# Three order changes in a two-layer attention and expert kernel: weight splits, scatters, gathers

## The chip, the cores and the metric

The kernel runs on one core of one Trainium2 chip. The metric is the device time of one execution in microseconds (us), the median over several executions. A second source is one profiled execution, from which all rows of the trace below come.

## The reference, cut to what matters

The input x has 16 x 256 = 4096 tokens of 256 numbers. Two layers follow each other, each an attention and a feed-forward part, each with a residual addition:

```python
x = x + xattn0(layernorm(x), ctx, mask)         # 16 heads of 16, 256 keys per batch row
h = layernorm(x)
logits = h @ router_w + router_b                # 16 experts
topv, topi = top_k(logits, 4)                   # 4 experts per token
gu = einsum('th,ehf->tef', h, gate_up) + gate_up_bias
act = (clip(up) + 1) * gate * sigmoid(1.702 * gate)
x = x + sum over the 4 experts of softmax(topv) * (act @ down + down_bias)
x = x + xattn1(layernorm(x), ctx)               # the same width, attention over the batch axis
x = x + (silu(x @ wg.T) * (x @ wu.T)) @ wd.T    # on layernorm(x), width 768
```

## The kernel before, in words

The program has four stages in a row: attention of layer 0, the routed experts, attention of layer 1, the last feed-forward. The change touches the two attention stages, which share one function, `attention`. It is called with `routing` for layer 0 (it also computes the router) and with `adding` for layer 1 (its input is the sum of x and of four expert rows per token, which are fetched by index).

Each attention works on 16 units of 256 tokens and is a software pipeline written out by hand: `run_units(step)` runs `step(u)` on every engine for u from -5 to the end, and one iteration u works on several units at once. Within an iteration, TensorE (PE), ScalarE (ACT) and VectorE (DVE) go through 16 steps k, one per head. In iteration u the scores and their row maxima are those of unit u+2 (`ps_s`, L917, maxima at L735), the transposed scores and exponentials those of unit u (`ps_t`, L882, exponentials at L465), and the projections Q, K, V are those of unit u+3. Layer 0 uses u = -5 to 19, layer 1 u = -5 to 16. Each engine runs its own instructions in program order and waits on semaphores, and so does each DMA queue. The iterations before 0 fill the pipeline; the running loop is where all parts are alive.

At the turn from one iteration to the next, these lines matter:

- `L917`, k = 0: the first score matmul of unit u+2 waits until the Q and K rows of that unit have been copied into place by nine DMAs on SP's queue (L318 and L324, called the stack here). The last six leave when K of that unit is done at step k = 10.
- `L935`, k = 1: PE transposes row maxima into `ps_a`, and must wait until DVE has weighed the last result out of `ps_a` (L622, at DVE's k = 0, behind the first maximum).
- At the end of an iteration ACT runs `expert_high(e)` (L491, L492) and DVE `expert_low(e)` (L709) for the experts that `EXPERTS_AT` lists for this u. They split the f32 weights of one expert in `ro_raw` into two f16 parts in `ro_wexp`; the low part needs the high part. The raw weights (768 KB, two buffers) are loaded by ACT's DMA queue at k = 8. The first eight experts are split in this stage; the other eight share their space with the stacked Q and K, and are split in the expert stage.
- In iteration -3 the DVE runs `mask_flag` behind that split; PE waits for its result (`any_masked`, L611) before it branches into the loop.

GpSimd (POOL) runs, per iteration: the second norm's small operations for unit u-2 (L416 to L422), on which ACT waits at k = 9 (L473); the context's split for unit u+4 (L427, L429); four scatters of unit u-4 (L408, `scatter(n, q)`, which write token numbers into a table in memory by an indirect DMA); the first norm's small operations for unit u+4 (L391 to L397) and a sum (L400), on which ACT waits at k = 13; the low part of the rows of unit u-2 (L447); and the other four scatters of unit u-4. In layer 1 there are no scatters; there POOL fetches the expert rows of unit u+5 with eight indirect DMAs (L384, `gather`) ahead of the first norm of unit u+4. Only in iteration -4 they come behind the norm of unit 0. `constants()` sets some tiles once, in layer 1 only `l_v` (L366), behind the first gather.

Of the kernel before, what the change touches and what calls it, by code (L numbers as in the profile page):

```python
# [26 lines left out]
QT = UNIT // P  # L27
# [12 lines left out]
EARLY = 8  # L40
# [42 lines left out]
def attention(nc, tag, bank, x_in, x_out, ctx_t, w, masks, query_rows, key_rows, rows=None, route=None, unused=None, feed=None):  # L83
# [4 lines left out]
    with ExitStack() as ctx:  # L88
# [4 lines left out]
        routing = route is not None  # L93
# [139 lines left out]
            counters["dve"] += [stats2_done, mv2_done, logits_done, best_done, where_done, hot_done, took_done, ranked, prod_done, posf_done, pos_done, acc_done]  # L233
            counters["pool"] += [var2_done, rstd2_done, minus_done, shift2_done, xlo2_done]

        EXPERTS_AT = {-3: (0,), -2: (1, 2), -1: (3, 4), 0: (5, 6), 1: (7,)} if routing else {}
        ITERATIONS = range(-5, UNITS + (4 if routing else 1))

        def run_units(step, first=-5):
# [4 lines left out]
        def live(n):  # L244
            return 0 <= n < UNITS
# [20 lines left out]
        with nc.Block() as block:  # L266
# [84 lines left out]
            def _(pool):  # L351
# [26 lines left out]
                def gather(n):  # L378
                    if adding and live(n):
                        pool.wait_ge(added, c1 + 8 * (n - 1))  # L380
                        pool.wait_ge(tables_loaded, 32)
                        for q in range(QT):
                            for k in range(K):
                                nc.gpsimd.indirect_dma_start(picked[:, n % 2, q, k], None, y_rows,  # L384
                                                             bass.IndirectOffsetOnAxis(ap=slots[:, n * QT + q, k:k + 1], axis=0)).then_inc(picked_up[n % 2], 16)
# [16 lines left out]
                def scatter(n, q):  # L402
                    pool.wait_ge(pos_done, c1 + n + 1)
                    pool.wait_ge(gp, 13)
                    pool.wait_ge(table_set, 16)
                    t = n * QT + q
                    for k in range(TOP):
                        nc.gpsimd.indirect_dma_start(route.table, bass.IndirectOffsetOnAxis(ap=route.pos[:, t, k:k + 1], axis=0),  # L408
                                                     token_id[:, t:t + 1], None).then_inc(scattered, 16)

                def step(u):
                    n = u - 2
                    if routing and live(n):
                        pool.wait_ge(mv2_done, c1 + 2 * n + 2)
                        pool.wait_ge(xn2_done, c1 + 2 * n)
                        nc.gpsimd.tensor_scalar(rstd2[:], mv2[:, :, 1], EPS, None, ALU.add).then_inc(var2_done, 1)  # L416
                        nc.gpsimd.tensor_scalar(shift2[:], mv2[:, :, 0], -1.0, None, ALU.mult).then_inc(minus_done, 1)
                        pool.wait_ge(var2_done, c1 + n + 1)
                        nc.gpsimd.tensor_tensor(rstd2[:], rstd2[:], half[:], ALU.pow).then_inc(rstd2_done, 1)
                        pool.wait_ge(minus_done, c1 + n + 1)  # L420
                        pool.wait_ge(rstd2_done, c1 + n + 1)
                        nc.gpsimd.tensor_tensor(shift2[:], shift2[:], rstd2[:], ALU.mult).then_inc(shift2_done, 1)  # L422
                    n = u + 4
                    if live(n):
                        pool.wait_ge(ctx_loaded[n % 2], 16 * (n // 2 + 1))
                        pool.wait_ge(v_done, c1 + n - 1)
                        nc.gpsimd.tensor_copy(chi[:, n % 2], cin[:, n % 2]).then_inc(chi_done, 1)  # L427
                        pool.wait_ge(chi_done, c1 + n + 1)
                        nc.gpsimd.tensor_tensor(clo[:, n % 2], cin[:, n % 2], chi[:, n % 2], ALU.subtract).then_inc(clo_done, 1)  # L429
                    if routing and live(u - 4):  # L430
                        scatter(u - 4, 0)
                    if u > -5:
                        if u > -4:
                            gather(u + 5)
                        first_norm(u + 4)
                        if u == -4:
                            gather(u + 5)
                            if routing:
                                constants()
                    else:  # L440
                        gather(u + 5)
                        if not routing:
                            constants()
                    n = u - 2
                    if routing and live(n):
                        pool.wait_ge(xhi2_done, c1 + n + 1)
                        nc.gpsimd.tensor_tensor(xh[:, n % 2, :, 1], xn2[:], xh[:, n % 2, :, 0], ALU.subtract).then_inc(xlo2_done, 1)  # L447
                    if routing and live(u - 4):
                        scatter(u - 4, 1)

                run_units(step)
                if unused is not None:
# [3 lines left out]
            def _(act):  # L456
                start(act, counters["act"])

                def step(u):
# [49 lines left out]
                    for k in range(H):  # L509
                        if routing and k == 13 and live(u - 2):  # L510
                            turned(u - 2)
                        if live(u):
                            if routing and u == 0 and k == 0:
                                act.wait_ge(table_set, 16)
                            exps(k)
                        if routing and k == 9 and live(u - 2):
                            norm_again(u - 2)
                        if routing and k == 11 and live(u - 2):
                            norm_high(u - 2)
                        if k == 1 and live(u + 3):  # L520
                            act.wait_ge(xt_done, c1 + u + 4)
                            act.wait_ge(q_done, c1 + u + 3)
                            nc.scalar.copy(xhi[:], ps_b[:]).then_inc(xhi_done, 1)
                        if k == 2 and live(u + 1):
                            act.wait_ge(mtr_done, c1 + u + 2)
                            if u + 1:
                                act.wait_ge(m_stacked, 32 * (u + 1))
                            nc.scalar.activation(mt[:, 0, :], ps_a[0:H, 0, :], ACT.Copy, scale=1.0 / MSTEP).then_inc(mh_done, 1)
                        if k == 2 and live(u - 1):
                            numerators(u - 1, 1)  # L530
                        if k == 6 and live(u + 3):
                            project_high(u + 3, 0, q_done, ps_b, bq, qs_stacked, qh_done)
                        if k == 9 and live(u - 1):
                            act.wait_ge(at_done, c1 + u)
                            act.wait_ge(wo_done, c1 + u - 1)
                            nc.scalar.copy(ahi[:], ps_a[:]).then_inc(ahi_done, 1)
                        if k == 10 and live(u + 3):
                            project_high(u + 3, 2, k_done, ps_b, bk, ks_stacked, kh_done)
                        if k == 11 and live(u):
                            numerators(u, 0)  # L540
                        n = u + 4
                        if k == 13 and live(n):
                            act.wait_ge(shift_done, c1 + n + 1)
                            act.wait_ge(xt_done, c1 + n)
                            for q in range(QT):
                                nc.scalar.activation(xn[:, q], xin[:, n % XB, q], ACT.Identity, bias=shift[:, q:q + 1], scale=rstd[:, q:q + 1]).then_inc(xn_done, 1)  # L546
                        n = u + 3
                        if k == 14 and live(n):
                            act.wait_ge(v_done, c1 + n + 1)
                            act.wait_ge(pv_done, c1 + 4 * (n - KQ + 1))  # L550
                            act.wait_ge(gp, 6)
                            nc.scalar.activation(v1[:, n % KQ, :, :, 0:DH], ps_b[:].rearrange("p q (h d) -> p q h d", d=DH),
                                                 ACT.Copy, scale=1.0 / WS).then_inc(v1_done, 1)
                        if routing and u == -4 and k == 15:
                            act.wait_ge(w_low, 4)
                            act.wait_ge(flagged, 2)
                            for e in range(2):
                                route.load_expert(act, e, e_loaded[e])
                        if k == 8:
                            for e in EXPERTS_AT.get(u, ()) + ((EARLY, EARLY + 1) if routing and u == 3 else ()):  # L560
                                if e >= 2:
                                    act.wait_ge(e_low, 2 * (e - 1))
                                    route.load_expert(act, e, e_loaded[e % 2])
# [1278 lines left out]
```

## Time and profile before

| what | value |
|---|---|
| median of three executions | 1487.99 us (1485.45 to 1493.13) |
| profiled execution, its own time | 1475.79 us |
| its span, first to last instruction | 1473.9 us |
| PE busy | 1153.6 us, 78% of the span |
| DVE busy | 972.4 us, 66% |
| POOL busy | 825.2 us, 56% |
| ACT busy | 741.7 us, 50% |
| mean granted clock of PE | 0.92 of full speed |

Busy time is summed over the span, so it mixes stages that have different limits; matmuls are pipelined, and a busy PE is not one at its peak. The stages in this execution: attention of layer 0 from 0 to 477 us, the experts to 912, attention of layer 1 to about 1303, the last feed-forward to the end. The granted clock is either full speed (2.4 GHz) or half of it (1.2 GHz); a value between them is a mean over a stretch.

### The profile page before, as it was taken

Reading aid. Unit: us, or ns where it says so; the run is one execution under the profiler, and the core shown is the slowest. Engines: PE = TensorE matmul, PEld = TensorE weight load, DVE = VectorE, ACT = ScalarE, POOL = GpSimd, SP = SyncE. Lnnn points to the kernel's source line nnn. Section 1 sums busy time; section 2 is a strip of 40 time slices with the busy share of each in tenths; the row PEclk is TensorE's granted clock in tenths of the full one; section 3 lists DMA queues with packets and bytes.
Section 4 is the critical chain, followed back from the end, with each engine's and each line's share of the span. In section 5 each row is a group of like instructions: output and inputs, shape, how many; then the busy total and the mean of one; then the engine's idle time right before and its main releaser. Section 6 shows DMA issues by size and latency. Waiting matters only on the chain. (4 is left out here: it accounts for less than half of the span.)

```text
span 1473.9 us, 34906 instructions
## 1 busy us (share of the span) xinstructions
PE 1153.6 (78%) x11011; PEld 871.1 (59%) x11012; DVE 972.4 (66%) x2207; ACT 741.7 (50%) x1455; POOL 825.2 (56%) x983
## 2 busy tenths in 40 slices
PE   3788999999860478899999996137887888849997
PEld 2456666666540366789998885125666666625554
DVE  4878878888630477566668894446777887426652
ACT  2367667676650255455555553114555666624442
POOL 5213366766576566577767772677667772005442
PEclk9889999999985699899999999577999999979999
DMA  6533442321110146543333342654475542122221
GB/s 181 123 94 99 123 91 73 91 80 51 43 41 8 49 143 155 84 124 114 114 114 110 100 115 72 144 137 123 131 202 141 140 131 64 42 72 72 86 71 58
DMA packets 138997, 147.59 MB, mean 100 GB/s; under 512 B 39848, under 2 KB 114648, under 8 KB 138840
## 3 DMA queue, kind: packets, MB, share of 16 engines
q1 hardware_dynamic: 112144, 95.45, 22.9%
q0 software_dynamic: 17920, 37.84, 11.1%
q10 hardware_dynamic: 8800, 12.59, 3.1%
q8 instruction: 77, 1.26, 0.4%
q14 instruction: 56, 0.46, 0.2%
HBM read 81.82 MB, written 38.40 MB: 82 GB/s over the span
## 5 line engine op out<-in xcount | busy, mean ns | idle before, releaser
L465 ACT ACTIVATE l_pt<-l_ps_t 128x512 f32<-128x512 f32 (+1 forms) x512 | 242.8, 492 | 222.0 <-PE l_ps_t L882 214.3
L735 DVE TENSOR_REDUCE l_mx<-l_ps_s 128x2 f32<-128x512 f32 (+1 forms) x512 | 275.6, 549 | 106.5 <-PE l_ps_s L917 103.2
L1371 PE MATMUL cp_ps_g<-cp_xt,ro_wexp 128*128 128x256 f16 x1920 | 228.9, 277 | 27.0 <-ACT cp_xt L1311 17.1
L1371 PEld LDWEIGHTS cp_ps_g<-cp_xt,ro_wexp 128*128 x1920 | 185.6, 99 | 56.2 <-issue 32.8
L1229 POOL DMA_INDIRECT cp_rows<-moe_rows,cp_now x160 | 163.9, 1025 | 93.9 <-POOL cp_now L1224 66.1
L384 POOL DMA_INDIRECT l_picked<-expert_rows,l_slots x128 | 142.0, 1110 | 38.6 <-issue 37.2
L408 POOL DMA_INDIRECT row_tokens<-l_token_id,ro_pos x128 | 125.8, 983 | 42.4 <-issue 42.3
L1287 DVE TENSOR_SCALAR cp_gate<-cp_ps_g,ex_g_bias 128x256 f32<-128x256 f32 x160 | 69.9, 478 | 89.7 <-PE cp_ps_g L1371 89.7
L917 PE MATMUL l_ps_s<-ro_wexp 96*128 96x256 f16 x512 | 103.3, 287 | 25.1 <-issue 8.1
L1320 ACT CAST cp_a_hi<-cp_act_f 128x512 f16<-128x512 f32 x80 | 49.4, 618 | 142.1 <-DVE cp_act_f L1296 140.5
L1234 POOL TENSOR_TENSOR cp_a_lo<-cp_act_f,cp_a_hi 128x512 f16<-128x512 f32 x80 | 95.8, 1197 | 35.8 <-ACT cp_a_hi L1320 34.6
L1386 PE MATMUL cp_ps_y<-ro_wexp,cp_a_hi 128*128 x640 | 114.1, 273 | 0.0
L917 PE MATMUL l_ps_s<-l_ks,l_qs 104*128 104x128 f16 x512 | 74.7, 234 | 38.4 <-DMA l_ks<-l_nat 27.8
L400 POOL TENSOR_TENSOR l_xin<-l_xin,l_bo 128x512 f32<-128x512 f32 x32 | 40.9, 1279 | 113.8 <-ACT l_xn L546 110.4
L882 PE MATMUL l_ps_t<-ro_wexp 100*128 100x256 f16 x512 | 99.1, 276 | 3.6 <-ACT l_pt L465 3.2
L1550 POOL TENSOR_TENSOR ff_hlo<-ff_hf,ff_hhi 128x512 f16<-128x512 f32 x48 | 56.2, 1177 | 81.3 <-ACT ff_hhi L1579 81.3
L1311 ACT COPY cp_xt<-cp_ps_x 128x1024 f16<-128x1024 f16 x80 | 80.3, 1004 | 17.0 <-PE cp_ps_x L1356 16.7
L1386 PE MATMUL cp_ps_y<-ro_wexp,cp_a_lo 128*128 x320 | 87.2, 273 | 0.0
L1291 DVE SCALAR_TENSOR_TENSOR cp_up<-cp_up,cp_gate 128x512 f32<-128x512 f32 x80 | 83.8, 1048 | 2.8
L832 PE MATMUL l_ps_b<-l_chi,l_wk 128*128 128x256 f16 x256 | 56.5, 288 | 23.2 <-DVE l_nat L631 23.2
L882 PE MATMUL l_ps_t<-l_qs,l_ks 108*128 108x128 f16 x512 | 71.1, 227 | 2.9 <-ACT l_pt L465 1.5
L917 PEld LDWEIGHTS l_ps_s<-ro_wexp 96*128 96x128 f16 x512 | 46.7, 102 | 45.1 <-issue 21.5
(246 smaller groups left out, 2835.5 us busy)
## 6 DMA issues: line engine op xcount, KB each, us to landing
expert_rows<-cp_yout SPq DMA_DIRECT2D x80, 256.0 KB
l_cin<-in_ctxT SPq DMA_DIRECT2D x32, 256.0 KB
x<-l_yout SPq DMA_DIRECT2D x64, 128.0 KB
ro_wexp<-l_nat SPq DMA_DIRECT2D x48, 128.0 KB
ro_wexp<-l_nat SPq DMA_DIRECT2D x96, 64.0 KB
l_qs<-l_nat SPq DMA_DIRECT2D x48, 128.0 KB
l_ks<-l_nat SPq DMA_DIRECT2D x96, 64.0 KB
ro_raw<-in_gate_up ACTq DMA_DIRECT2D x10, 512.0 KB, 4.7
```

Source lines behind the costliest of these rows:

```text
L384: nc.gpsimd.indirect_dma_start(picked[:, n % 2, q, k], None, y_rows, bass.IndirectOffsetOnAxis(ap=slots[:, n * QT + q, k:k + 1], axis=0)). ...
L408: nc.gpsimd.indirect_dma_start(route.table, bass.IndirectOffsetOnAxis(ap=route.pos[:, t, k:k + 1], axis=0), token_id[:, t:t + 1], None).th ...
L465: nc.scalar.activation(pt[:, h % 8], ps_t[:, at % 2, :, 0:span], ACT.Exp).then_inc(exp_done, 1)
L735: nc.vector.reduce_max(mx[:, n % 2, :, 8 * (k % 2) + k // 2], ps_s[:, at % 2, :, 0:span], AX_X).then_inc(max_done, 1)
L882: last = nc.tensor.matmul(ps_t[:, at % 2, kt, 0:span], ks[0:rows_t, u % KQ, key_head, kt * P:kt * P + P], qs[0:rows_t, u % KQ, h // 2, see ...
L917: last = nc.tensor.matmul(ps_s[:, at % 2, q, 0:span], qs[0:rows_s, n % KQ, h // 2, q * P:q * P + P], ks[0:rows_s, n % KQ, key_head, seen], ...
L1229: nc.gpsimd.indirect_dma_start(rows[:, n, h], None, route.rows_dram[:, :], bass.IndirectOffsetOnAxis(ap=now[:, n, h:h + 1], axis=0)).then_ ...
L1234: nc.gpsimd.tensor_tensor(a_lo[:, b], act_f[:, b], a_hi[:, b], ALU.subtract).then_inc(alo_done, 1)
L1291: nc.vector.scalar_tensor_tensor(up[:, b], up[:, b], (1 + LIMIT) * WS, gate[:, b], ALU.min, ALU.mult).then_inc(upg_done, 1)
L1311: nc.scalar.copy(xt[:, 1 - b], ps_x[:, 1 - b]).then_inc(xt_copied, 1)
L1371: last = nc.tensor.matmul(ps_g[:, b, m], route.wexp[:, bass.ds(e, 1), cols:cols + P].rearrange("p o n -> p (o n)"), xt[:, b, part, c], sta ...
L1386: last = nc.tensor.matmul(ps_y[:, b, h], a[:, b, c, h * P:h * P + P], route.wexp[:, bass.ds(e, 1), cols:cols + D].rearrange("p o n -> p (o ...
```

## The change

Three edits, all in `attention`:

1. The splits of the first eight experts, one or two per iteration from -3 to 1 before, go one per iteration into iterations 1 to 8: expert 0 at the end of iteration 1, expert 7 at the end of iteration 8. Their loads move with them (experts 0 and 1 are still loaded in iteration -4, expert e from 2 on at k = 8 of iteration e+1), and the loads of experts 8 and 9 move from iteration 3 to 10.
2. In layer 0, a unit's eight scatters are issued together at the end of iteration u for unit u-3, where before four went ahead of the first norm and four behind the low part, both for unit u-4.
3. In layer 1, iteration -4 issues the gather of unit 1 and then the constants ahead of the first norm of unit 0; before, the constants came in iteration -5 and this gather behind the norm.

```diff
-        EXPERTS_AT = {-3: (0,), -2: (1, 2), -1: (3, 4), 0: (5, 6), 1: (7,)} if routing else {}
+        EXPERTS_AT = {u: (u - 1,) for u in range(1, EARLY + 1)} if routing else {}
...
-                    if routing and live(u - 4):
-                        scatter(u - 4, 0)
-                    if u > -5:
-                        if u > -4:
-                            gather(u + 5)
+                    if routing:
                         first_norm(u + 4)
                         if u == -4:
-                            gather(u + 5)
-                            if routing:
-                                constants()
+                            constants()
                     else:
                         gather(u + 5)
-                        if not routing:
+                        if u == -4:
                             constants()
+                        first_norm(u + 4)
...
-                    if routing and live(u - 4):
-                        scatter(u - 4, 1)
+                    if routing and live(u - 3):
+                        for q in range(QT):
+                            scatter(u - 3, q)
...
-                            for e in EXPERTS_AT.get(u, ()) + ((EARLY, EARLY + 1) if routing and u == 3 else ()):
+                            for e in EXPERTS_AT.get(u, ()) + ((EARLY, EARLY + 1) if routing and u == EARLY + 2 else ()):
```

## Rows read from the trace of the kernel before

**Rows 1.** Stretch: us, busy PE, PEld, DVE, ACT, POOL, clock, DMA share, GB/s.

```profile
105.20:375.00 269.80, 246.76 (x2485) 178.37 (x2484) 220.38 (x566) 186.29 (x374) 147.44 (x207) 1.00 0.34 86
```

**Rows 2.** Timeline of PE, two turns: start, us, what [idle before <-releaser].

```profile
120.32 0.38 PE L882 MATMUL l_ps_t<-ro_wexp 100*128 100x256 f16 x2
...
122.46 0.38 PE L917 MATMUL l_ps_s<-ro_wexp 96*128 96x256 f16 x2 [1.31 <-issue]
...
125.83 0.38 PE L935 MATMUL l_ps_a<-l_ident,l_mx 128*16 128x128 f32 x2 [1.11 <-DVE l_an L622]
...
144.32 0.39 PE L882 MATMUL l_ps_t<-ro_wexp 100*128 100x256 f16 x2
...
147.18 0.39 PE L935 MATMUL l_ps_a<-l_ident,l_mx 128*16 128x128 f32 x2
```

**Rows 3.** Timeline of DVE at the first of these two turns.

```profile
122.93 1.83 DVE L709 SCALAR_TENSOR_TENSOR ro_wexp<-ro_raw,ro_wexp 128x1024 f16<-128x1024 f32 x2 [0.98 <-ACT ro_wexp L492]
```

**Rows 4.** Timeline of PE at two later turns of the running loop.

```profile
167.69 0.38 PE L917 MATMUL l_ps_s<-ro_wexp 96*128 96x256 f16 x2 [0.35 <-issue]
...
259.95 0.38 PE L917 MATMUL l_ps_s<-ro_wexp 96*128 96x256 f16 x2 [0.62 <-issue]
...
262.14 0.39 PE L935 MATMUL l_ps_a<-l_ident,l_mx 128*16 128x128 f32 x2
```

**Rows 5.** Timeline of PE and DVE at turns while the pipeline fills.

```profile
35.38 0.58 PE L917 MATMUL l_ps_s<-ro_wexp 96*128 96x256 f16 x2 [5.03 <-DVE l_any_masked L611]
...
54.02 0.59 PE L917 MATMUL l_ps_s<-ro_wexp 96*128 96x256 f16 x2 [2.95 <-DMA ro_wexp<-l_nat]
...
97.47 0.38 PE L917 MATMUL l_ps_s<-ro_wexp 96*128 96x256 f16 x2 [2.17 <-issue]
...
101.72 0.58 PE L935 MATMUL l_ps_a<-l_ident,l_mx 128*16 128x128 f32 x2 [0.87 <-DVE l_an L622]
...
52.67 3.56 DVE L709 SCALAR_TENSOR_TENSOR ro_wexp<-ro_raw,ro_wexp 128x1024 f16<-128x1024 f32 x4 [0.58 <-ACT ro_wexp L492]
```

**Rows 6.** Timeline of SP's DMA queue: the last six copies of three stacks.

```profile
26.55 3.76 SPq L324 DMA_DIRECT2D ro_wexp<-l_nat  x6
...
47.55 4.56 SPq L324 DMA_DIRECT2D ro_wexp<-l_nat  x6
...
89.78 4.14 SPq L324 DMA_DIRECT2D ro_wexp<-l_nat  x6
```

**Rows 7.** Busy time of a stretch; timeline of PE, first Q product.

```profile
98.40:105.00 6.60, 5.73 (x35) 3.13 (x34) 6.08 (x11) 3.79 (x9) 0.00 (x0) 0.50 0.02 6
...
105.34 0.27 PE L832 MATMUL l_ps_b<-l_xhi,l_wq 128*128 128x256 f16 x1
...
128.39 0.27 PE L832 MATMUL l_ps_b<-l_xhi,l_wq 128*128 128x256 f16 x1
```

**Rows 8.** Costliest groups, the scatters; timeline of POOL and ACT in the loop.

```profile
L408 POOL DMA_INDIRECT row_tokens<-l_token_id,ro_pos x128 | 125.8, 983 | 42.4 <-issue 42.3
...
189.52 1.17 POOL L447 TENSOR_TENSOR l_xh<-l_xn,l_xh 128x512 f16<-128x512 f32 x1
...
202.35 1.08 ACT L473 ACTIVATE l_xn<-l_yout,l_shift,l_rstd 128x256 f32<-128x256 f32 x2
```

**Rows 9.** Timeline of POOL and DVE at the start of layer 1's attention.

```profile
933.93 3.52 POOL L366 MEMSET l_v<- 128x4096 f32 x1
...
946.37 0.24 POOL L391 TENSOR_SCALAR l_rstd<-l_mv 128x2 f32<-128x2 f32 x1 [7.12 <-DVE l_mv L721]
...
972.52 0.24 POOL L391 TENSOR_SCALAR l_rstd<-l_mv 128x2 f32<-128x2 f32 x1
...
958.85 0.87 DVE L631 SCALAR_TENSOR_TENSOR l_nat<-l_ps_b,l_bk,l_nat 128x256 f16<-128x256 f32 x2 [2.53 <-ACT l_nat L500]
...
964.54 3.28 DVE L643 SCALAR_TENSOR_TENSOR l_xin<-l_picked,l_wts,l_xin 128x256 f32<-128x256 f32 x8 [4.81 <-DMA l_picked<-expert_rows,l_slots]
...
968.59 0.30 DVE L721 BATCH_NORM_AGGREGATE l_mv<-l_stats 128x2 f32<-128x6 f32 x2
```

## The prediction, made before the changed kernel ran

> **What bounds the kernel now.** I read the slices of the page first, to find the stages, and then the timeline of each engine at the places that the change touches. Three stretches matter.
>
> In the running loop of layer 0 PE is busy 246.8 of 269.8 us [rows 1], and no other engine comes near; between the turns of the iterations it hardly waits. So whatever makes PE wait at a turn is added to the time in full. [Rows 2] show two turns: one with an expert's split at its end (the first three rows) and one without. From the last transposed score of an iteration (L882) to the transposition of the maxima (L935) PE needs 5.51 us with the split (125.83 less 120.32) and 2.86 without (147.18 less 144.32). The reader is to see the two waits in the first case: 1.31 for the stack and 1.11 for DVE.
>
> While the pipeline of layer 0 fills, each turn has a wait of its own [rows 5]: for the flag of the mask, for the stack, for DVE behind a split. At the start of layer 1 POOL sets the pace: it idles 7.12 us ahead of the first norm of unit 0, and the norm of unit 1 comes with no idle at all, straight behind a gather, 3.6 us after its statistics are ready (968.89) [rows 9].
>
> **The change, part by part. The splits in the loop.** Iterations 1 to 8 each end in one split. Iteration 1 had one already, so seven turns are new. ACT's two parts come behind its last exponential, and DVE's 1.83 us only behind these [rows 3]; queued behind it on DVE are the first maximum and the weighing that L935 needs. A turn thus grows by 5.51 - 2.86 = 2.65 us [rows 2], seven by 18.5. Part of it is there already: at four of the seven turns PE waits 0.35 to 0.69 us for the stack, the first and the last of these in [rows 4], 2.0 together, and the stack lands while the split runs. That leaves 16.5 us. The loads' issues go with the splits, two per iteration at k = 8, some ten microseconds ahead of use as now; nothing for them. Bounds: 7.8 below (seven times the 1.11 of the turn where the stack's wait came first), 18.5 above.
>
> The clock comes on top. PE then stands still for 2.0 to 2.65 us at each of the seven turns. In [rows 5] the waits of 2.95 and 2.17 us stand ahead of stretches at half clock; the second is the stretch at 0.50, that is 1.2 GHz, in [rows 7]. The wait of 1.31 was followed by full clock, 2.4 GHz, all through [rows 1]. So I let all seven turns fall to half. The price from the nearest row: from L935 to the first Q product PE takes 3.62 us at half clock (105.34 less 101.72) and 2.56 at full (128.39 less 125.83) [rows 2, 5, 7]: 1.06 us, seven times 7.4. Bounds: nothing, and half of the 5.73 us that PE was busy in the whole low stretch [rows 7], 2.9 per turn, 20 in all. I take 7.4, because it is the same stretch of code. The loop then costs 23.9.
>
> The Trainium skill bears on this (TensorE: Matmul & The Clock Gate, HAM oscillation): a wait that comes back with every tile sends the engine back to the low clock every time, and the transition is paid once per tile. The trace agrees as far as the two waits above go. By this rule all seven turns pay, as in the sum; if only waits above the 2.17 of the trace did, the three turns without a stack wait would pay 3.2, and the total would be 4.2 lower.
>
> **The splits no longer in the filling.** Four turns lose seven experts.
> - The first: PE waited 5.03 us, until 35.38, for the flag, which DVE computes behind a split [rows 5]. Without it the stack is late next: its last copy is issued by 30.31 and, with the 1.91 us that the next stack took from its last issue (52.11) to PE's start at 54.02, lands at 32.2 [rows 5, 6]. Gain 3.2; at least 1.8, DVE's share of one split [rows 3].
> - The second: the stack still lands at 54.02, but DVE was in a split of two experts until 56.23 and could have taken the first maximum at 54.6 [rows 5]: 1.6, at least 0.5 since PE is slow there anyway.
> - The third has the same pattern, with PE's own work at the low clock in front: 0.5, between nothing and 1.6.
> - The fourth: the stack took 3.55 us after its last issue (93.92 to 97.47), with the loads of two experts beside it [rows 5, 6]. With 1.91 the score starts at 95.83, and L935 follows 2.19 later, as at the turn without a split in [rows 4], at 98.0 instead of 101.72: 3.7. PE's wait falls below one that cost the clock, so the 1.06 above comes back too: 4.8 (3.7 to 6.6, by the 2.9).
>
> Together 10.1, between 6.0 and 13.0.
>
> **The scatters.** One costs (125.8 + 42.4) / 128 = 1.31 us of POOL [rows 8], so eight are 10.5. Their number does not change. Behind them waits the second norm, and behind that ACT at L473: from the end of L447 at 190.69 to L473 at 202.35 there are 11.7 us [rows 8]. Eight scatters leave 1.2 for the norm's four small operations, 0.24 each or more (the same operation in [rows 9]). It is just in time, and in iterations 2 to 9 the stall at the turn adds slack. At the end of the stage POOL works off its scatters alone: four fewer stand behind the last low part, 5.2 us less, but these four used to fill POOL's wait for ACT between norm and low part. I take nothing, with -5.2 and +3 (half a microsecond in six iterations) as bounds.
>
> **The gather of unit 1.** POOL reaches it at 946.37 - 7.12 - 3.52 = 935.7, without the constants [rows 9]. Eight at the 1.31 of a scatter and the 3.52 of the constants end at 949.7: the norm of unit 0 is 3.4 later. DVE's last work on unit 0's K ends at 959.72 now, at 963.1 then; the addition of unit 1's rows follows it, 1.4 ahead of the 964.54 at which they land now, and the norm of unit 1 can start at 967.5 instead of 972.52. POOL is free at 949.7 + (972.52 - 946.37) - 10.5 = 965.4, so DVE is late next. Gain 5.0; bounds: nothing, if two gathers in flight land more slowly, and 7.1, the whole idle time.
>
> **Sum.** 23.9 - 10.1 + 0 - 5.0 = +8.8. The profiled execution took 1475.8, so it would take 1484.6. That execution lies 12.2 below the median shown, and I add the difference to the median: 1496.8.
>
> **The rivals.**
> - *The clock holds* (the other side). The loop's turns cost their waits and no more: 16.5 - 15.1 = +1.4, 1489.4, no change that shows. For it: PE works densely on both sides of the wait. Against it: the wait of 2.17. It decides at 3.2 us per turn, the waits' mean of 2.36 and 0.85 for the clock: below that the kernel is within 0.5% (7.4 us, about what a measurement tells from no change).
> - *Each fall is dear*, 2.9 as in the whole stretch of [rows 7]: 16.5 + 20.3 - 15.1 = +21.7, 1509.7. Against it: the loop is dense behind the turn, the filling was not.
> - *The filling returns more*, 13.0 where its low clock goes too: +5.9, 1493.9.
> - *The gather returns nothing*: +13.8, 1501.8. For it: rows for unit 0 come in beside weights and x.
> - *The splits are mostly hidden*: 7.8 and no falls, -7.3, 1480.7. Against it: the first wait in [rows 2] was there for another reason and stood in for the split's.
>
> **How the numbers follow.** Chances: the sum 0.40, the clock holds 0.20, dear falls 0.12, the filling 0.12, the gather 0.11, hidden splits 0.05. The predicted time is that of the first, with 1492 to 1502 as its own range. Dropping most of the hidden splits and the upper half of the dear falls, the range is 1483 to 1508. Faster by over 0.5% means below 1480.5: half of the hidden splits and a little of the clock's case, 0.05. Slower means above 1495.4: the gather's case, dear falls, six tenths of the sum's case, some of the filling's, 0.50. The rest, 0.45, lies between.
>
> **What would show it.** Right: at the turns of iterations 2 to 8 DVE's L709 stands ahead of the first maximum, PE's L935 waits about 2.5 us for it, and the clock falls behind; PE's first score starts near 32; the norm of unit 1 in layer 1 comes five microseconds earlier against its stage's start; the low part and L473 keep their places. Wrong: turns that grow by much less than 2.4, a clock at full speed through the loop, or ACT waiting for POOL at L473.

## The result, and the profile after

The change made the kernel slower: 1505.55 us (1500.17 to 1511.20, four executions) against 1486.72 (1481.43 to 1493.13) beside it, a ratio of 1.0147, 95% interval [1.0106, 1.0188]. Run again with more executions of before it gave 1.0123 [1.0087, 1.0159]. So it costs 18 to 22 us where 8.8 were forecast: the direction and the range were right, the size was not.

The profiled execution of after took 1507.66 us (span 1505.8, mean clock 0.907). The first view cuts the loop at the transpositions of the maxima (L931 now, L935 before), from iteration 1 on. Columns: stretch, us, busy PE, clock, DMA share, GB/s.

```profile
98.69:121.74 23.05, 19.62 (x198) 1.00 0.24 70
121.74:147.32 25.58, 21.62 (x199) 0.93 0.25 73
147.32:174.84 27.52, 24.02 (x212) 0.88 0.39 94
174.84:205.98 31.14, 25.50 (x211) 0.84 0.52 90
205.98:230.66 24.68, 21.06 (x215) 1.00 0.55 104
```

The same view of the kernel before, three iterations of its loop:

```profile
125.83:147.18 21.35, 19.97 (x198) 1.00 0.19 55
147.18:169.88 22.70, 20.99 (x216) 1.00 0.63 161
169.88:191.90 22.02, 20.82 (x216) 1.00 0.27 77
```

Before, an iteration takes about 22 us at full clock all through [rows 1]. After, the clock falls in most of them, and one takes 31. From the transposition in iteration 2 to that in iteration 9 ("iterations 2 to 9" below, seven of them) the loop takes 187.74 us (121.74 to 309.48), 158.33 before; the trace of before is a lucky one, as will be seen. The turn itself, on PE and on DVE in the kernel after:

```profile
141.80 0.38 PE L878 MATMUL l_ps_t<-ro_wexp 100*128 100x256 f16 x2
...
147.32 0.39 PE L931 MATMUL l_ps_a<-l_ident,l_mx 128*16 128x128 f32 x2 [2.59 <-DVE l_an L618]
```

```profile
144.41 1.83 DVE L705 SCALAR_TENSOR_TENSOR ro_wexp<-ro_raw,ro_wexp 128x1024 f16<-128x1024 f32 x2 [0.98 <-ACT ro_wexp L488]
146.16 0.69 DVE L731 TENSOR_REDUCE l_mx<-l_ps_s 128x2 f32<-128x512 f32 x1
146.76 0.41 DVE L618 TENSOR_TENSOR l_an<-l_ps_a,l_rec 128x256 f32<-128x256 f32 x1
```

These answer to [rows 2, 3]. The turn takes 5.52 us, as the one turn with a split before (5.51), against 2.86: the split stands in front of the first maximum and the weighing, and PE waits 2.59 us for them.

At the start, the first score came later (40.13 for 35.38 us in [rows 5]), though no split stands there any more. PE, DVE and POOL of after:

```profile
40.13 0.38 PE L913 MATMUL l_ps_s<-ro_wexp 96*128 96x256 f16 x2 [1.87 <-DMA ro_wexp<-l_nat]
```

```profile
14.77 7.86 DVE L597 TENSOR_SCALAR l_mbias<-ro_raw 128x1024 bf16<-128x1024 int32 x1 [1.13 <-issue]
```

```profile
14.98 3.51 POOL L365 MEMSET ro_wexp<- 96x4096 f32 x1
18.43 3.51 POOL L366 MEMSET l_v<- 128x4096 f32 x1
```

and PE and DVE in the profile of the second run of the same kernel, where the first score came at 31.75, close to the 32.2 of the prediction:

```profile
31.75 0.38 PE L913 MATMUL l_ps_s<-ro_wexp 96*128 96x256 f16 x2 [1.86 <-DMA ro_wexp<-l_nat]
```

```profile
13.55 0.69 DVE L597 TENSOR_SCALAR l_mbias<-ro_raw 128x1024 bf16<-128x1024 int32 x1
```

The mask operation takes 0.69 us when it is through before POOL begins its constants (at 15.31 there). When POOL begins before that, it lasts until both memsets are done: here the second one ends at 21.94 (18.43 and its 3.51), and the operation 0.69 later, at 22.63. When the masks land decides it: the second of their two loads, issued at 6.58, took 8.2 us to land here and 5.9 in the second run. The Trainium skill (SBUF — State Buffer, SBUF: two separate sides) has a rule that bears on this: VectorE, in an operation that uses two ports, and GpSimd share a port pair as an exclusive lock; whichever starts first has it for its whole instruction, and the other is blocked. The trace agrees that one blocks the other. It does not agree on the order: by the records the DVE operation starts 0.21 us before the first memset and still waits for both. Whether this operation is one of those that use two ports, no run shows.

### The profile page after: what moved, and what is told of

It reads as the page before. It is cut to its first block and busy times, and to the rows that moved or that the text cites. A ratio compares the mean times of both kernels' runs of the same rounds, so it can differ in the third digit from the quotient of the medians.

```text
span 1505.8 us, 34906 instructions
## 1 busy us (share of the span) xinstructions
PE 1172.2 (78%) x11011; PEld 882.7 (59%) x11012; DVE 980.3 (65%) x2207; ACT 741.3 (49%) x1455; POOL 831.5 (55%) x983
## 5 line engine op out<-in xcount | busy, mean ns | idle before, releaser
L878 PE MATMUL l_ps_t<-ro_wexp 100*128 100x256 f16 x512 | 102.7, 284 | 1.6 <-ACT l_pt L461 1.1
L1307 ACT COPY cp_xt<-cp_ps_x 128x1024 f16<-128x1024 f16 x80 | 80.3, 1004 | 17.1 <-PE cp_ps_x L1352 16.8
L828 PE MATMUL l_ps_b<-l_chi,l_wk 128*128 128x256 f16 x256 | 60.1, 301 | 22.6 <-DVE l_nat L627 20.8
L828 PE MATMUL l_ps_b<-l_xhi,l_wq 128*128 128x256 f16 x256 | 63.3, 312 | 12.8 <-DVE l_xlo L753 12.8
```

The source lines that it names most:

```text
L828: last = nc.tensor.matmul(out, x, y, start=i == 0, stop=i == len(ops) - 1)
L878: last = nc.tensor.matmul(ps_t[:, at % 2, kt, 0:span], ks[0:rows_t, u % KQ, key_head, kt * P:kt * P + P], qs[0:rows_t, u % KQ, h // 2, see ...
```

## The experiments

Three kernels carry one edit each, one puts the scatters together at another place, one is the whole change without one edit, and the rest change the whole at one place or more. Ratios are to the kernel before on the same chip.

**The splits alone.** Only the lines of `EXPERTS_AT` and of the loads of experts 8 and 9.

> Only the split of one expert per iteration 1 to 8, with its loads; scatters and gather as before. By the terms of the sum, 23.9 for the loop less 10.1 for the filling: +13.8 us, 1.009. Theory A (what the trace of after suggests: long waits for the stack beside the loads come on top of the splits): the loop costs about 29 and the filling gives 9, so +18 to +22, 1.012 to 1.015. Rival B (the extra time lies in the other two edits): +14 or less.

Measured: 1.0089 [1.0052, 1.0126], 13.3 us: the sum's figure; theory A's lowest, 18, lies at the upper end of the interval. In its trace the first score comes at 32.87, the stretch from there to iteration 2 takes 79.48 us (90.45 before), and iterations 2 to 9 take 188.07, as in the whole change.

**The gather alone.** Only the order of gather, constants and first norm.

> Only unit 1's rows gathered, and the constants set, in front of unit 0's norm. By the sum -5.0 us, 0.9966. The trace of after shows 2.8 from the first gather of layer 1 to its first transposition of maxima: 0.998. Rival: two gathers in flight slow each other, 1.000.

Measured: 0.9940 [0.9904, 0.9976], 8.9 us less; the sum's 5.0 lies inside. POOL at the start of layer 1:

```profile
929.23 0.97 POOL L384 DMA_INDIRECT l_picked<-expert_rows,l_slots  x1 [1.44 <-DMA l_wts<-next_weights]
...
954.85 3.53 POOL L366 MEMSET l_v<- 128x4096 f32 x1
...
958.47 0.24 POOL L391 TENSOR_SCALAR l_rstd<-l_mv 128x2 f32<-128x2 f32 x1
...
977.41 0.23 POOL L391 TENSOR_SCALAR l_rstd<-l_mv 128x2 f32<-128x2 f32 x1 [3.09 <-DVE l_mv L718]
```

and the first gather before:

```profile
921.27 0.97 POOL L384 DMA_INDIRECT l_picked<-expert_rows,l_slots  x1 [1.40 <-DMA l_wts<-next_weights]
```

Counted from the first gather, the norm of unit 0 is 4.1 us later and that of unit 1 is 3.1 earlier than in [rows 9]; forecast were 3.4 and 5.0. DVE is late next there, as forecast. This trace's iterations 2 to 9, with splits and scatters as before, take 164.55 us, not the 158.33 of the trace of before: that one was lucky by some six.

**The scatters alone.**

> Only the eight scatters of a unit together, an iteration earlier and behind the low part. By the sum 0: 0.999 to 1.001. Rival: eight scatters in a row delay the second norm and with it ACT, half a microsecond in each of twelve iterations: +6 us, 1.004.

Measured: 1.0046 [1.0014, 1.0077], 6.9 us more. Not the sum's nothing; nor is it the rival's way, for ACT waits for POOL at L472 only once in the running loop, 0.20 us, and the last iterations, where it waits more, take no longer in all (102.2 us from the maxima of iteration 13 to the last scatter, 101.7 before). What this trace shows, apart from a late start (first score at 42.56, see "The start held"), lies right behind the first eight scatters of the stage, issued from 175.63 to 185.70: the iteration there takes 29.84 us instead of 22, and PE stands still in the middle of a product.

```profile
201.33 0.59 PE L831 MATMUL l_ps_b<-l_wv,l_chi 128*128 128x256 f16 x2 [5.91 <-issue]
```

The windows around it (us, busy PE, clock, DMA share, GB/s):

```profile
182.00:186.00 4.00, 3.30 (x37) 1.00 0.06 10
186.00:190.00 4.00, 3.70 (x41) 1.00 1.46 90
190.00:194.00 4.00, 3.92 (x38) 1.00 1.42 9
194.00:198.00 4.00, 1.41 (x19) 0.98 0.98 19
198.00:202.00 4.00, 0.67 (x3) 0.50 0.53 56
```

The queue that carries SP's copies (q1) and that of the scatters (q0) in the 16 us from 184 (packets, MB, share of 16 engines; above 100% the times of packets overlap on an engine):

```profile
q1 hardware_dynamic: 572, 0.51, 103.8%
q0 software_dynamic: 64, 0.00, 0.3%
```

and in the kernel before, in the 16 us from 196, at the first scatters there:

```profile
q1 hardware_dynamic: 774, 0.68, 32.6%
```

The DMA engines are occupied almost all the time and from 190 on move little: 1.038 x 16 x 16 / 572 = 0.46 us for a packet, 0.11 before. Added up over 40 to 520 us, the packets of more than 0.6 us ("slow packets" below) on SP's and ACT's queues take 533 us of the engines' time here and 133 before. The profile shows no semaphore that PE waits for in that pause. It is the first eight that do this: the slow packets take 250 us in the iteration behind them, 50 to 75 in each of the next three, and under 20 in each of the six after those, though eight scatters stand in every one.

**Eight scatters at the place of the first four.** This parts the number in a row from the place.

```diff
                     if routing and live(u - 4):
                         scatter(u - 4, 0)
+                        scatter(u - 4, 1)
...
-                    if routing and live(u - 4):
-                        scatter(u - 4, 1)
```

> The kernel before, with the eight scatters of a unit together at the place of its first four, in front of the first norm, and not an iteration earlier behind the low part. Theory A (it is the eight in a row that slow the DMA packets behind them): three to four times the slow packets of before, 1.002 to 1.006. Rival B (it is the place, late in the iteration and up to the copies of Q): as before, 0.999 to 1.001.

Measured: 1.0055 [1.0021, 1.0090], theory A. The iteration behind the first eight takes 33.7 us, the slow packets take 593 us, and the same queue in the 16 us from 178 reads:

```profile
q1 hardware_dynamic: 966, 0.85, 106.3%
```

With the splits where they were, it is the eight in a row, at either place, and above all the first eight of the stage.

**The whole change once more, and three kernels beside it.**

> The whole change once more, on one chip with the next three. Theory A (the three edits add up; the first figure of 1.0147 came from few executions): the splits' +13.4, the gather's -8.9 and the scatters' +6.9 give +11.4, 1.008. Rival B (the edits hinder each other): 1.013 to 1.017.

Measured: 1.0123 [1.0087, 1.0159], nearer to rival B; but the three single figures are wide, and the fit further down shows that they add up to this as well.

**The loads ahead of the stack.**

```diff
-                        if k == 8:
+                        if k == 2:
                             for e in EXPERTS_AT.get(u, ()) + ((EARLY, EARLY + 1) if routing and u == EARLY + 2 else ()):
```

> The whole change, but the loads of the experts' weights are issued at k = 2 of the same iteration, ahead of the copies of Q and K for the stack and not beside them. Theory A (the loads at k = 8 make the stack late in some turns): the waits of 4.23, 2.51 and 4.53 us at the first scores fall to the 0.7 or less of before, 8 to 10 us come back of the 20, and the kernel stands at about 1.007. Rival B (the stack is late because the splits and the low clock make everything behind them late): no change, 1.013 to 1.015.

Measured: 1.0031 [0.9995, 1.0066], better than either theory had it, and not by A's mechanism. The long waits at the first score are gone, but iterations 2 to 9 take 187.14 us as before: where the stack is late, it stands in for the split's wait, and once it is early, all turns but one wait for the split. One thing did change, the iteration with the loads of experts 8 and 9: 22.05 us instead of 29.07. That is half of the 14 us between 1.0123 and 1.0031; where the other half went, this trace does not show.

**The start held.** POOL waits for the mask operation.

```diff
                 def constants():
                     if routing:
+                        pool.wait_ge(flagged, 2)
```

> The whole change, but POOL waits for DVE's mask operation before it sets the constants. Theory A (where POOL's two memsets of 3.51 us are under way when DVE's mask operation begins, that operation lasts some 7 us, in all three profiled kernels with the scatters together and in none of the three without): the operation takes 0.7 us, the first score comes at 32 to 33 instead of 40, and the time falls by up to 7 to 8 us against the whole change. Rival B (the collision is chance, and as frequent before): 2 to 4 us less. Rival C (POOL sets the constants too late, and the values or the second half of K wait for them): no gain.

Measured: 1.0091 [1.0059, 1.0124], about 5 us under the second run of the whole change beside it; the mask operation takes 0.72 us, and the first score comes at 33.25. The intervals overlap, so the gain itself is not shown; 5 lies between rival B's 2 to 4 and theory A's bound of 7 to 8. The scatters do not bring the collision about every time: the second run of the whole change did not have it. In the profiles without this wait it stands in four of the seven with eight scatters in a row and in none of the five with four. Nothing of the scatter edit stands ahead of the constants, so chance is the likelier, but one execution of each kernel does not settle it: a part of the time put down to the scatters here may be late starts.

**The clock kept.** PE is given idle products in front of the wait at the turn.

```diff
+                        if routing and k == 1 and 2 <= u <= 9:
+                            for _ in range(16):
+                                nc.tensor.matmul(ps_o[:, 0, 0], ident16[:], mbias[:, 0, 0], start=True, stop=True)
                         if k == 1 and live(u + 1):
```

> The whole change, with 16 idle matmuls of 256 columns (1.8 us at full clock, into a part of PSUM that is free) on PE ahead of the transposition of the maxima in iterations 2 to 9, so that PE works through most of each wait. Theory A (each fall of the clock costs 1.06 us, as in the sum): the falls at these turns vanish, the iterations 2 to 8 become 7.4 us shorter in all, the time 0.5% less. Rival B (a fall costs nothing, because the path through DVE and ACT sets the pace behind the turn): the same time. Rival C (2.9 each): 20 us less.

Measured: 1.0094 [1.0060, 1.0127], 0.3% under the whole change beside it, which is A's sign without being resolved. The trace says more. Iterations of this kernel:

```profile
113.50:137.51 24.01, 22.05 (x214) 1.00 0.26 78
137.51:162.19 24.68, 22.75 (x228) 1.00 0.36 104
162.19:197.26 35.07, 25.02 (x228) 0.90 0.64 78
197.26:222.11 24.85, 22.73 (x228) 1.00 0.59 105
```

and the same of the whole change, second run:

```profile
114.19:139.41 25.22, 21.29 (x199) 0.93 0.26 75
139.41:166.85 27.44, 23.77 (x212) 0.87 0.39 88
166.85:197.45 30.60, 25.57 (x211) 0.84 0.59 96
```

With the clock held, the first two are 1.2 and 2.8 us shorter, though the waits at the turn stand. The third holds the first scatters (a pause of 7.14 us here) and eats what was gained.

**The splits inside the iteration.** Loads an iteration earlier; core of the edit on DVE:

```diff
+                        if k in (5, 13):
+                            for e in EXPERTS_AT.get(u, ()):
+                                expert_low(e, 1 if k == 5 else 0)
-                    for e in EXPERTS_AT.get(u, ()):
-                        expert_low(e)
```

> The whole change, but an expert's load is issued an iteration earlier at k = 2, ACT's two parts come behind the exponential of k = 3, DVE's small part behind the weighing of k = 5 and its large part behind the statistics of k = 13, where DVE idles 0.6 to 0.9 us in the trace of after. Theory A (a split costs what it costs only because it stands at the turn, in front of the first maximum): the turns shrink to the 2.9 us of before and keep the clock, the loop loses 20 of its 24 us, and the kernel is at 0.990 to 0.997 of before. Rival B (DVE and ACT are full, a split costs its 1.8 us wherever it stands): 13 us of the 24 stay, 1.000 to 1.005.

Measured: 0.9918 [0.9887, 0.9950], theory A, 30 us under the whole change beside it. Iterations of its loop:

```profile
143.72:165.85 22.13, 20.94 (x215) 1.00 0.40 121
165.85:200.18 34.33, 24.20 (x215) 0.85 1.02 99
200.18:222.62 22.44, 20.99 (x215) 1.00 0.51 87
```

The work is the same, and without the turn's wait the iterations are back at 21.5 to 24.7 us and full clock. Only the one behind the first scatters is long.

**Without the scatter edit.** The whole change, its scatters as before.

> The change without its scatter edit: splits one per iteration and the gather in front, the scatters in two fours as before. Theory A (eight scatters in a row leave DMA packets that take over 0.6 us each where 1 KB takes 0.04 else, and these hit the loads and the stack, which the split edit has moved into the same iterations): the two edits alone give 1.0089 - 0.0060 = 1.003, so 12 to 16 us come back of the whole change's 20, and the iteration with the loads of experts 8 and 9 falls from 29 to 24 us. Rival B (the scatters cost their 6.9 us alone and nothing more beside the splits): 1.008 to 1.009.

Measured: 1.0090 [1.0054, 1.0126]: rival B. The scatters cost in the whole about what they cost alone, 1.0135 (the mean of the two runs of the whole) less 1.0090 against 1.0046. Theory A's place was right: the iteration with the loads of experts 8 and 9 takes 23.30 us here, 29.07 and 28.94 with eight scatters just ahead of the loads, and the stack is late there. First the whole change, then this kernel:

```profile
332.75:361.82 29.07, 22.89 (x215) 0.90 0.68 126
...
357.73 0.58 PE L913 MATMUL l_ps_s<-ro_wexp 96*128 96x256 f16 x2 [4.53 <-issue]
```

```profile
336.33:359.63 23.30, 20.98 (x215) 1.00 0.63 147
...
357.44 0.38 PE L914 MATMUL l_ps_s<-ro_wexp 96*128 96x256 f16 x2 [0.67 <-issue]
```

But this trace gave the time back elsewhere: each of the eight turns lost the clock, and iterations 2 to 9 took 199.64 us. There the scatters in a row cost nothing that the traces show: 187.74 and 186.98 with them, 188.07 (the splits alone) and 199.64 with fours; and the iteration behind the first scatters is long in all four, 30.6 to 34.1 us. Beside the moved loads fours slow the packets too: 344 and 380 us of slow packets, against 477 and 465 with eights.

**The best version.** Splits inside, gather in front, scatters in fours; then the same with the start held.

> The splits inside the iteration and the gather in front, the scatters in two fours as before. Theory A: the iteration with the first scatters of unit 0 falls from 34 us to 24 to 27, the time to 0.985 to 0.989 of before. Rival B (the slow packets are hidden, since the kernel with them is already 0.8% under before): 0.992.

> The same, and POOL waits for DVE's mask operation before it sets the constants. Theory A (the collision at the start hits some executions of every kernel): 2 to 4 us less than without, 0.983 to 0.987. Rival B (it is hit in none or the wait costs as much): no difference.

Measured: 0.9902 [0.9859, 0.9946] and 0.9869 [0.9820, 0.9919]. Both beat before; the steps from 0.9918 to 0.9902 and on to 0.9869 have the forecast sign and are smaller than their intervals. The executions of the first of the two fall into two groups, 1473 to 1476 and 1487 to 1499 us, for a reason that no run shows. A's fall of the long iteration did not come: in the second trace two iterations, 5 and 7, still take 32.28 and 31.12 us, with waits for the stack of 8.21 and 7.04. So four scatters at a time beside expert loads can slow the packets as well; which loads, was not tried.

## Why the prediction was right in direction and wrong in size

A least-squares fit of three terms to the seven ratios of the kernels that hold the change as it is or parts of it (the two scatter kernels counted as one edit), weighted by their intervals, gives splits +16.8 us (plus or minus 4.2), gather -5.6 (4.2), scatters +8.0 (3.0), together 19.2; no ratio lies further from the fit than two thirds of its half interval. Within these errors the three edits add up.

**The step that failed is the scatters' "I take nothing".** It counted their issue on POOL, where their number does not change, and asked only who waits behind POOL. That part held. What was left out is what eight in a row do to the DMA queues: the copies and loads behind them, which the split edit has moved into the same iterations. 8.0 against 0, with +3 as the upper bound, is most of the missing 10.4 us. Alone, the scatters pay it behind the first eight (29.84 and 33.67 us for an iteration of about 22). In the whole change that iteration is long already, beside the loads, and what they add shows in iteration 10: 29.07 and 28.94 us against 23.30, 6 us. The Trainium skill (DMA: Bandwidth & Descriptors, Specifications) says that a transfer under 512 B is done as read, modify, write; a scatter's packets are of 4 B. Whether that is why the engines stay occupied behind them, no run here shows; the scatters' own packets take 0.3% of the engines' time in the window above.

**The splits in the loop: right, one term too small.** The turn is 5.52 us as forecast. Of the eight turns into iterations 2 to 9 in after, six are of this length and two longer (8.80 and 7.14), where the stack came late. The clock fell at seven of them, six of the seven new ones and the old one, nearly as the sum had it and against the rival in which it holds. That waits as short as 2 us do it was an assumption; in after, those of 1.99 to 4.23 us had a fall behind them, and the turn whose wait came in two parts, 1.04 and 1.40, had none. It is not so every time: the first turn of the splits alone waited 2.28 us and kept the clock. But the price of 1.06 us, read from the way to the first Q product, was too small: an iteration at a mean clock of 0.93 has 1.5 us more of busy PE than the 20.1 of a kernel that kept it there (21.62 against 20.14 in the trace of the early loads), and at 0.88 it has 3.0 more than the 21.0 that the iterations at full clock have. At 0.88 the half clock outlasts the 3.62 us of the stretch that the price was read from. The iteration of the early loads:

```profile
119.86:143.88 24.02, 20.14 (x199) 1.00 0.27 78
```

In the traces of the kept clock it was 1.2 or 2.8 us of time per turn, between the sum and the dear falls; seven at about 1.5 would make the splits' 13.8 into the 16.8 of the fit. That is an estimate, and within the fit's error.

**The filling: right, a little more.** First score at 30.9 to 33.3 where nothing collides (forecast 32.2), and 7 to 11 us less from there to iteration 2; both together 10 to 15, against 10.1 forecast.

**The gather: right in its path, a little less in the trace.** 4.1 later and 3.1 earlier for 3.4 and 5.0; one of the first eight gathers took 4.84 us there, 3.67 before, and the forecast let them take no longer. Timed it is 5.6 for 5.0, with an error of 4.2.

**The loads, "nothing for them": wrong in one iteration.** Those of experts 8 and 9 cost 6 us in iteration 10, but only behind eight scatters at once; it is counted in the scatters' 8.0.

**The trace against the median.** The loop of before's profiled execution was some six us under that of a second kernel with the same loop; adding its 12.2 us back to the median was right, and these six are half of them.

What stays open is why the first scatters slow the packets and the later ones less; why PE, with no semaphore pending, stands still meanwhile (instruction packets pass through the same engines; that they are late is argued, not shown); how much of the timed 8.0 is late starts; and the timed price of the clock, 0.3% with intervals that overlap.

## What to carry to other kernels

An operation is priced where it stands: the same split cost 2.65 us and the clock at the turn, in front of what the bound engine waits for, and next to nothing inside the iteration, where DVE idles. When small indirect DMAs are moved together, ask what is next on the DMA queues, not only what is next on the engine that issues them; and when loads are moved beside them, ask it again, for here fours were then slow too. And take a loop's length from more than one trace before a few microseconds are argued from it.

## What the runs showed of the hardware that was not expected

- Behind the first eight scatters of 128 numbers each, packets of the copy queue took 0.46 us on average for 16 us, four times as long as at the first scatters of the kernel before. Behind later groups of eight it was far less.
- A DVE operation of 0.69 us took 7.86, 6.92, 8.28 and 7.09 us in four profiles, where POOL's memsets began before it was through (in two of them 0.21 and 0.37 us after it had started), and 0.69 to 0.72 in the others. A semaphore wait on POOL avoids it (0.72).
- Waits of 1.7 to 2.6 us on PE, some 25 us apart, brought the clock to half at almost every turn of the loop. With idle products in the wait, seven of eight turns kept it.
